# Identity products for TensorE in five of its waits, in a vision-transformer tower

## The chip, the cores and the metric

The kernel runs on one core of one Trainium2 chip. The metric is the time of one execution on the device in microseconds (us); the median of several runs is compared.

## The reference

Sixteen images of 3 x 96 x 96 go through a small tower, in float32. Each image becomes 36 patches and one class token of width 192, so there are 16 x 37 = 592 tokens. Four residual layers follow, each on a layer-normed input:

```
h = tokens(x)                                   # layernorm, 768 -> 192, layernorm, + positions
h = h + retention_attention(layernorm(h))       # 12 heads of 16, decay in place of softmax, gate, layernorm
h = h + gqa_and_moe(layernorm(h))               # causal attention, 12 query heads on 3 key heads of 64;
                                                # router: top 2 of 16 experts, each 192 -> 2*384 -> 192
h = h + bitlinear_attention(layernorm(h))       # rows rounded to int8, weights to -1, 0, 1; 12 heads of 16
h = h + gated_experts(layernorm(h))             # 8 experts of 128, top 2, and one shared expert
```

The third layer is a `bitlinear` before its attention and another one after it. Each of the two norms a row, scales it by 127 over its largest value, rounds it and multiplies it with ternary weights:

```
xq = clip(round(xn * scale), -128, 127) / scale          # scale = 127 / max|xn| of the row
wq = clip(round(w * wscale), -1, 1) / wscale              # wscale = 1 / mean|w|
```

## The kernel before

The tokens lie in six tiles of 111 rows (three images each), in two groups of three tiles (`g`). There is no scheduler: each engine has its own program, written by hand in the order in which it runs, and the engines meet by semaphores (`wait_ge`, `then_inc`). Each engine runs its instructions strictly in this order, so an instruction that waits holds all that stand behind it on its engine.

TensorE writes into four PSUM slots, `slot0` to `slot3`, of two banks of 512 float32 columns each. `take` hands them out in a ring: it makes TensorE wait until the reader of the slot's former contents is done (`freed_by` of that use), and returns the slot. All other engines find a slot by its key.

The places of the kernel that matter here, in order of time:

- **The router of the second layer.** TensorE computes `ranks` (L603, L606), VectorE turns them into positions of the tokens in blocks of 128 per expert (L1494 to L1533, which ends with `slots_found`), TensorE sums these into the list of the rows of each block (`slot_ids`, L617), and VectorE makes two index lists of it (L1537 to L1543, `slots_ready`). Behind that VectorE sums the absolute ternary weights (L1555, `tern_summed`) and TensorE adds these over the partitions (`tern_sum`, L624). Both products of TensorE stand behind a wait, and in the program the wait for the data comes ahead of `take`.
- **The expert blocks.** GpSimd gathers the rows of a block by an indirect DMA (L997). For each of 19 blocks TensorE turns them (L634), multiplies with the up weights (L645 and L650), and, one block later, with the down weights (L661). VectorE copies the result out (L1588, `block_out`), and GpSimd scatters it to memory (L1007). Behind the last block stands a branch (L680): six further blocks run when the router needs them, which it does not for these inputs.
- **The tokens' return.** When all scatters have landed, SyncE loads the rows back in the order of the tokens. VectorE adds them to `h` (L1648), norms and rounds them (L1622 to L1641, `quantised`), and `turn_ints(0, 0)` turns the rounded rows (L692) on TensorE. The scales (L702) and the projections (L712, L365) follow, and then the scores of the third layer (L722, L727). The second group is `turn_ints(1, 1)`.
- **The last projection.** Behind the attention of the third layer its result is rounded again, group by group: `turn_ints(0, 2)`, `project_out3(0)`, `turn_ints(1, 3)`, `project_out3(1)` (L692 and L365), and VectorE adds the result to `h` (L1727).
- **The fourth layer.** The rows are turned (L356), multiplied for the shared expert (L798), for its router (L365) and for the eight experts (L585, L596).

In line numbers of the profile, a helper's line stands for all that call it: L365 is every projection of rows, L356 every turn from rows to columns, L692 every turn of rounded rows.

Of the kernel before, what the change touches and what calls it, by code (L numbers as in the profile page):

```python
# [104 lines left out]
def vit_tower(nc, consts, patches, patch_cols, w_patch, ln1_gb, rows_e, pos_rows, cls_rows, slopes, wqk1, wv1, wo1, wg1, wg2,  # L105
              norm_cols, norm2_wide, wqk2, wv2, wout2, wrouter0, w_gate_up, w_down, w_tern, g_tern, w_gate1, gate_bias,
              w13, w2, out):
    with ExitStack() as ctx:
        S = Semaphores(nc, ctx)

        def sb(name, shape, dt=F32):
            return ctx.enter_context(nc.sbuf_tensor(name, shape, dt))
# [38 lines left out]
        ident_bf = sb("ident_bf", [128, 128], BF16)  # L151
# [139 lines left out]
        def group_tiles(g):  # L291
            return range(g * GROUP, (g + 1) * GROUP)
# [7 lines left out]
        def on_tiles(ap, n=GROUP):  # L300

            return ap.unsqueeze(1).to_broadcast([ap.shape[0], n, ap.shape[1]])
# [8 lines left out]
        def take(pe, key, *freed_by):  # L311

            n = ring["uses"] % RING
            for s, value in ring["freed"][n]:
                pe.wait_ge(S[s], value)
            ring["freed"][n] = list(freed_by)
            ring["uses"] += 1
            slot_of[key] = psum[n]
            return psum[n]
# [28 lines left out]
        def _(pe):  # L348
            mm, tr = nc.tensor.matmul, nc.tensor.transpose

            def rows_to_columns(src, g, key, ready, *freed_by):

                slot = take(pe, key, *freed_by)
                for c in range(2):
                    for i, t in enumerate(group_tiles(g)):
                        last = tr(slot[0:KH, c, i * ROWS:(i + 1) * ROWS], src[:, t, c * KH:(c + 1) * KH],  # L356
                                  ident[0:ROWS, 0:ROWS])
                last.then_inc(S[ready], 1)
# [13 lines left out]
            slot = take(pe, "embed_rows", ("bias_rows_ready", 1))  # L372
            for c in range(PCH):
                mm(slot[0:ROWS, 0, 0:E], ln1_sb[:, 1, c:c + 1].to_broadcast([128, ROWS]), wp_sb[:, c, :],
                   start=(c == 0), stop=(c == PCH - 1))
# [5 lines left out]
            for g in range(GROUPS):  # L381
                pe.wait_ge(S[f"patch_cols{g}"], 16)
                slot = take(pe, ("embed", g), ("embed_biased", g + 1))
                for i in range(GROUP):
                    for c in range(PCH):
                        last = mm(by_tile(slot)[:, i, :], patch_t[:, g, c, i * ROWS:(i + 1) * ROWS], wg_patch[:, c, :],
                                  start=(c == 0), stop=(c == PCH - 1))
# [6 lines left out]
            for g in range(GROUPS):  # L394
                pe.wait_ge(S["x_normed"], g + 1)
                rows_to_columns(xn, g, ("x0_t", g), "x_turned", ("x_t_ready", g + 1))
                pe.wait_ge(S["x_t_ready"], g + 1)
                for m in range(3):
                    slot = take(pe, ("qk1", g, m), ("qk1_silu", 3 * g + m + 1))
                    for b in range(2):  # L400
                        for c in range(2):
                            last = mm(slot[:, b, 0:COLS], wqk1_sb[:, c, b, m, :], x_t[:, c, gcols(g)],  # L402
                                      start=(c == 0), stop=(c == 1))
                    last.then_inc(S["qk1_done"], 1)
                project_rows(x_t, wv1_sb, g, ("v1", g), "v1_done", ("v1_silu", g + 1))
                slot = take(pe, ("g1", g), ("g1_copied", g + 1))
                for c in range(2):
                    last = mm(slot[0:KH, 0, 0:COLS], wg1_sb[:, c, :], x_t[:, c, gcols(g)], start=(c == 0), stop=(c == 1))
                last.then_inc(S["g1_done"], 1)
                pe.wait_ge(S["g1_copied"], g + 1)  # L410
                for u, parts in enumerate(((0, 1), (2,))):
                    slot = take(pe, ("gate1", g, u), ("gate1_tanh", 2 * g + u + 1))
                    for b, m in enumerate(parts):
                        last = mm(slot[:, b, 0:COLS], wg2_sb[:, m, :], g1_t[:, gcols(g)], start=True, stop=True)
                    last.then_inc(S["gate1_done"], 1)
# [61 lines left out]
            for g in range(GROUPS):  # L477
                pe.wait_ge(S["x_normed"], 2 + g + 1)
                rows_to_columns(xn, g, ("x1_t", g), "x_turned", ("x_t_ready", 2 + g + 1))
                if g == 0:  # L480
                    project_out1(1)
                pe.wait_ge(S["x_t_ready"], 2 + g + 1)
                for u in range(4):
                    project_qk2(g, u)
                    if u:
                        swap_qk2(g, u - 1)
                project_rows(x_t, wv2_sb, g, ("v2", g), "v2_done", ("v2_copied", g + 1))
                swap_qk2(g, 3)
# [84 lines left out]
            for g in range(GROUPS):  # L573
                pe.wait_ge(S["x_normed"], 4 + g + 1)
                rows_to_columns(xr, g, ("m_t", g), "x_turned", ("m_t_ready", g + 1))
                pe.wait_ge(S["m_t_ready"], g + 1)
                project_rows(m_t, wr0_sb, g, ("logits0", g), "logits0_done", ("logits0_copied", g + 1))
# [24 lines left out]
            slot = take(pe, "ranks", ("ranks_used", 1))  # L602
# [5 lines left out]
            last.then_inc(S["ranks_done"], 1)  # L608


            pe.wait_ge(S["slots_found"], 1)
            slot = take(pe, "slot_ids", ("slots_ready", 1))
            for k in range(2):
                for t in range(TILES):
                    rows = min(ROWS, TOKENS - t * ROWS)
                    n = k * TILES + t
# [2 lines left out]
            last.then_inc(S["slot_ids_done"], 1)  # L619


            pe.wait_ge(S["tern_summed"], 2)
            slot = take(pe, "tern_sum", ("tern_mean_ready", 1))
            mm(slot[:, 0, 0:2], ones[0:KH, :], tern_abs[:], start=True, stop=True).then_inc(S["tern_sum_done"], 1)  # L624

            def run_blocks(when):
# [57 lines left out]

            def turn_ints(g, n):

                pe.wait_ge(S["quantised"], n + 1)
                slot = take(pe, ("ints_t", n), ("ints_t_ready", n + 1))
                view = slot[:].bitcast(BF16)
                for c in range(2):  # L690
                    for i, t in enumerate(group_tiles(g)):
                        last = tr(view[0:KH, c, i * 112:i * 112 + ROWS], q_int[:, t, c * KH:(c + 1) * KH],  # L692
                                  ident_bf[0:ROWS, 0:ROWS])
                last.then_inc(S["ints_turned"], 1)

            def project_ints(g):
                turn_ints(g, g)

                slot = take(pe, ("dq", g), ("dq_ready", g + 1))
                for i, t in enumerate(group_tiles(g)):  # L700
                    pe.wait_ge(S["diag_ready"], t + 1)
                    last = mm(slot[:, 0, i * ROWS:(i + 1) * ROWS], ones[0:ROWS, :], diag[:, t % 2, :],  # L702
                              start=True, stop=True)
                    last.then_inc(S["dq_done"], 1)
                pe.wait_ge(S["tern_ready"], 1)
                pe.wait_ge(S["ints_t_ready"], g + 1)
                for m in range(3):
                    slot = take(pe, ("qk3", g, m), ("k3_scaled", 3 * g + m + 1), ("q3_copied", 3 * g + m + 1))
                    for b in range(2):
                        for c in range(2):  # L710
                            at = b * 384 + m * 128
                            last = mm(slot[:, b, 0:COLS], tern[:, c, at:at + 128], q_int_t[:, c, gcols(g)],  # L712
                                      start=(c == 0), stop=(c == 1))
                    last.then_inc(S["qk3_done"], 1)
                project_rows(q_int_t, tern[:, :, 768:960], g, ("v3", g), "v3_done", ("v3_scaled", g + 1))
# [58 lines left out]
            turn_back3(TILES - 2)  # L774
            turn_back3(TILES - 1)
            turn_ints(0, 2)
            project_out3(0)
            turn_ints(1, 3)
            project_out3(1)

# [9 lines left out]
            for g in range(GROUPS):  # L790
# [5 lines left out]
                for part in range(2):  # L796
                    for c in range(2):
                        last = mm(shared[part][:, g, 0:live_cols(g)], w13(0)(c, part), x_t[:, c, gcols(g, live_cols(g))],  # L798
                                  start=(c == 0), stop=(c == 1))
# [1122 lines left out]
```

## Time and profile before

| | |
|---|---|
| median of 3 runs | 456.94 us (456.88 to 457.56) |
| the profiled execution: its own time | 457.24 us |
| span of its instructions | 455.3 us |
| TensorE busy, matmuls / weight loads | 355.1 us (78%) / 280.6 us (62%) |
| VectorE, ScalarE, GpSimd busy | 238.6 us (52%), 117.9 us (26%), 87.4 us (19%) |
| mean granted clock of TensorE | 0.846 of full speed |

The last row is a mean over time. TensorE's clock has two levels in this trace, 1.2 GHz (shown as 0.50) and 2.4 GHz (shown as 1.00); a value between them is a stretch in which it changed. The profiled execution took 0.3 us more than the median of the runs, and 1.9 us of its time lie outside the span.

### The profile page before, as it was taken

The numbers are of one execution on the slowest core, as the hardware profiler recorded it, in microseconds if no ns is written. First come the engines' busy times: TensorE is split into PE (matmuls) and PEld (weight loads), VectorE is DVE, ScalarE is ACT, GpSimd is POOL, SyncE is SP. The second block draws the span as 40 slices with busy tenths as digits, with TensorE's granted clock in tenths as the row PEclk, the third lists the DMA queues.
The fourth block names the chain that finished last, engine by engine and source line by source line (L and its number), as shares of the span: only waits on it lengthen the run. The fifth ranks groups of instructions, "written<-read, shape, count | busy, mean of one in ns | idle before, by whom it ended". The sixth has DMA issues, their size and how long they took to land.

```text
span 455.3 us, 6744 instructions
## 1 busy us (share of the span) xinstructions
PE 355.1 (78%) x2515; PEld 280.6 (62%) x2515; DVE 238.6 (52%) x675; ACT 117.9 (26%) x340; POOL 87.4 (19%) x107
## 2 busy tenths in 40 slices
PE   5959975879979878841599999705798827999996
PEld 5936664746656546831499999604576614777774
DVE  1886067456365552457622222248688895264554
ACT  0143310112266661110232233102154401411000
POOL 0315002033410110030765542300000001000000
PEclk9969998679999997965599999955589965589999
DMA  8991000130000000550189993186000000000001
GB/s 273 316 244 42 0 3 1 39 116 2 1 0 2 1 1 1 183 190 0 49 246 345 305 302 120 38 190 135 0 1 2 1 0 1 1 0 1 0 2 40
DMA packets 24014, 36.40 MB, mean 80 GB/s; under 512 B 2940, under 2 KB 18764, under 8 KB 23980
## 3 DMA queue, kind: packets, MB, share of 16 engines
q1 hardware_dynamic: 22097, 31.55, 23.9%
q0 software_dynamic: 1824, 4.36, 3.0%
q8 instruction: 22, 0.36, 0.3%
q14 instruction: 13, 0.10, 0.1%
q10 hardware_dynamic: 58, 0.03, 0.0%
HBM read 32.92 MB, written 3.13 MB: 79 GB/s over the span
## 4 chain that ended last, share of the span: by engine, by line
PE 58%; DVE 21%; ACT 6%; DMA 5%; issue 5%; SPq 3%; POOL 1%; POOLq 0%; DVEq 0%
PE slot L585 8%; PE slot L645 6%; PE slot L661 5%; PE slot L465 5%; ACT area_e L1084 4%; PE slot L596 4%; DVE nmax L1407 4%; PE slot L650 4%; PE slot L402 4%; PE slot L365 4%; DMA wg_sb<-wg 3%; PE slot L548 3%; SPq L812 3%; PE slot L474 2%; PE slot L798 2%
## 5 line engine op out<-in xcount | busy, mean ns | idle before, releaser
L918 POOL TENSOR_TENSOR rstd<-var_eps,half_neg 111x3 f32<-111x3 f32 x20 | 17.3, 867 | 180.6 <-DVE var_eps L1258 89.5
L1581 DVE TENSOR_TENSOR area_c<-area_c,slot 128x384 f32<-128x384 f32 x19 | 10.5, 554 | 49.8 <-ACT area_c L1152 49.8
L585 PE MATMUL slot<-x_t,area_a 96*128 96x259 f32 (+1 forms) x128 | 36.5, 440 | 0.0
L585 PEld LDWEIGHTS slot<-x_t,area_a 96*128 96x128 f32 x128 | 25.1, 202 | 10.3 <-issue 3.2
L1084 ACT ACTIVATE area_e<-slot,nmax 111x111 f32<-111x111 f32 x72 | 24.3, 361 | 14.4 <-DVE nmax L1407 14.4
L997 POOL DMA_INDIRECT area_c<-xs_dram,area_d x19 | 21.3, 1123 | 24.9 <-issue 24.9
L1007 POOL DMA_INDIRECT ys_dram<-area_c,area_d x19 | 18.7, 985 | 31.5 <-DVE area_c L1588 31.2
L465 PE MATMUL slot<-x_t,wqk_sb 96*128 96x333 f32 x64 | 21.4, 487 | 4.1 <-DVE z L1267 3.1
L1603 DVE TENSOR_TENSOR area_c<-area_c,slot 128x333 f32<-128x333 f32 (+1 forms) x18 | 7.5, 460 | 30.8 <-PE slot L585 22.1
L692 PE MATMUL slot<-ident_bf,xn 111*96 111x111 bf16 x24 | 3.2, 305 | 25.1 <-DVE xn L1641 25.1
L1407 DVE TENSOR_REDUCE nmax<-slot 111x6 f32<-111x666 f32 x24 | 19.9, 833 | 5.0 <-PE slot L727 2.6
L596 PE MATMUL slot<-area_b,area_c 128*111 128x192 f32 (+1 forms) x108 | 20.1, 329 | 0.0
L465 PEld LDWEIGHTS slot<-x_t,wqk_sb 96*128 96x128 f32 x64 | 13.2, 209 | 11.2 <-DVE z L1267 3.6
L1140 ACT ACTIVATE area_c<-slot,norm_wide_sb 128x128 f32<-128x128 f32 x38 | 11.9, 364 | 30.9 <-PE slot L634 30.9
L1438 DVE TENSOR_TENSOR area_b<-slot,area_d 128x333 f32<-128x333 f32 x12 | 6.1, 505 | 25.7 <-ACT area_d L1095 15.9
L692 PEld LDWEIGHTS slot<-ident_bf,xn 111*96 111x96 bf16 x24 | 2.4, 193 | 26.1 <-DVE xn L1641 25.9
L402 PE MATMUL slot<-x_t,wqk_sb 96*128 96x333 f32 x48 | 17.1, 522 | 1.6 <-ACT x_t L1035 1.6
L645 PE MATMUL slot<-area_c,area_e 128*128 128x128 f32 x144 | 18.0, 275 | 0.0
L1334 DVE TENSOR_TENSOR area_e<-slot,decay 111x666 f32<-111x666 f32 x12 | 9.5, 843 | 16.2 <-PE slot L423 16.2
L596 PEld LDWEIGHTS slot<-area_b,area_c 128*111 128x111 f32 (+1 forms) x108 | 16.1, 165 | 3.1 <-issue 2.5
L1167 ACT ACTIVATE area_c<-slot 128x333 f32<-128x333 f32 (+1 forms) x18 | 6.5, 415 | 42.7 <-PE slot L585 41.8
L1152 ACT ACTIVATE area_c<-slot 128x384 f32<-128x384 f32 x19 | 9.3, 491 | 31.9 <-PE slot L650 31.9
(252 smaller groups left out, 796.6 us busy)
## 6 DMA issues: line engine op xcount, KB each, us to landing
area_e<-w_gate_up SPq DMA_DIRECT2D x12, 576.0 KB, 6.2
area_a<-w_gate_up SPq DMA_DIRECT2D x7, 576.0 KB, 5.6
area_e<-w_down SPq DMA_DIRECT2D x12, 288.0 KB, 4.9
area_a<-patches SPq DMA_DIRECT2D x6, 336.0 KB, 9.5
area_a<-w_down SPq DMA_DIRECT2D x7, 288.0 KB, 4.6
area_b<-patch_cols SPq DMA_DIRECT2D x2, 999.0 KB, 8.5
area_a<-w SPq DMA_DIRECT2D x2, 864.0 KB, 12.2
area_c<-ys_dram SPq DMA_DIRECT2D x4, 252.0 KB, 4.7
```

Of the source, the lines that this page charges most:

```text
L365: last = mm(by_tile(slot, w.shape[2])[:, i, :], lhs[:, c, tile_cols(t)], w[:, c, :], start=(c == 0), stop=(c == 1))
L402: last = mm(slot[:, b, 0:COLS], wqk1_sb[:, c, b, m, :], x_t[:, c, gcols(g)], start=(c == 0), stop=(c == 1))
L465: last = mm(slot[:, b, 0:COLS], wqk2_sb[:, c, 2 * u + b, :], x_t[:, c, gcols(g)], start=(c == 0), stop=(c == 1))
L585: last = mm(slot[:, g, 0:live_cols(g)], w(c, part), columns[:, c, gcols(g, live_cols(g))], start=(c == 0), stop=(c == 1))
L596: last = mm(by_tile(slot, rows=rows)[:, i, :], hid[:, n % 2, c, t * ROWS:t * ROWS + rows], down[:, c, :], start=(c == 0), stop=(c == piece ...
L645: mm(slot[:, side, m * BLOCK:(m + 1) * BLOCK], up_wide[n % HELD][:, at:at + 128], xb_t[:, n % 2, 0, :], start=(m == 0), stop=False, skip_g ...
L650: last = mm(slot[:, side, m * BLOCK:(m + 1) * BLOCK], up_tall[n % HELD][half, m * 128:(m + 1) * 128], xb_t[half, n % 2, 1, :], start=False ...
L661: last = mm(slot[:, 0, 0:E], hid_t[:, n % 2, c, :], down_w[n % HELD][:, c, :], start=(c == 0), stop=(c == 2))
L997: nc.gpsimd.indirect_dma_start(xb[:, n % XB, :], None, xs_dram, bass.IndirectOffsetOnAxis(ap=source_u[:, n:n + 1], axis=0)).then_inc(S[f"b ...
L1007: nc.gpsimd.indirect_dma_start(ys_dram, bass.IndirectOffsetOnAxis(ap=dest_u[:, n:n + 1], axis=0), yb[:, n % YB, :], None).then_inc(S[f"blo ...
L1084: last = fn(p_buf[:, (TILES + t) % PB, at, :], src[0:ROWS, b, i * ROWS:(i + 1) * ROWS], ACT.Exp, bias=nmax[:, t, at:at + 1], accum_out=rsu ...
L1407: return v.tensor_reduce(dst, src, AX.X, ALU.max, negate=True)
```

## The change

A helper `busy(slot, products)` multiplies the identity `ident_bf` (128 x 128, bfloat16) with itself, read four times side by side, so that one product writes all 512 columns of the second bank of a slot. Nothing reads these results: the products that follow in the same slot overwrite those columns that are used, with `start=True`.

In three places of the program the order becomes: `take`, `busy`, wait for the data, the old products. These places make five calls with products: 24 ahead of `slot_ids`, 14 ahead of `tern_sum`, 60 ahead of the turn after the tokens' return (`turn_ints(0, 0)`), and 8 each ahead of the two turns of the last projection (`turn_ints(0, 2)` and `turn_ints(1, 3)`). `turn_ints(1, 1)` gets none. That is 114 products in all.

```diff
             mm, tr = nc.tensor.matmul, nc.tensor.transpose
 
+            def busy(slot, products):
+
+                for _ in range(products):
+                    mm(slot[:, 1, :], ident_bf[:], on_tiles(ident_bf[:], 4), start=True, stop=True)
+
...
 
+            slot = take(pe, "slot_ids", ("slots_ready", 1))
+            busy(slot, 24)
             pe.wait_ge(S["slots_found"], 1)
-            slot = take(pe, "slot_ids", ("slots_ready", 1))
...
 
+            slot = take(pe, "tern_sum", ("tern_mean_ready", 1))
+            busy(slot, 14)
             pe.wait_ge(S["tern_summed"], 2)
-            slot = take(pe, "tern_sum", ("tern_mean_ready", 1))
...
             def turn_ints(g, n):
 
+                slot = take(pe, ("ints_t", n), ("ints_t_ready", n + 1))
+                busy(slot, {0: 60, 2: 8, 3: 8}.get(n, 0))
                 pe.wait_ge(S["quantised"], n + 1)
-                slot = take(pe, ("ints_t", n), ("ints_t_ready", n + 1))
```

The change touches TensorE's program alone. The line numbers of that program grow by five to eight behind the helper, and the products all carry the helper's line L354.

On TensorE, from the router's ranks to the first expert block, this stands before (a row gives the line, the operation, what it writes and reads, the size of the output, and how often it repeats; `area_d` holds the positions, `used_u` the number of further blocks):

```order
L606 MATMUL slot<-hot_bf,ones_bf 111x16
L617 MATMUL slot<-area_d 128x50 x12
L624 MATMUL slot<-tern_abs,ones 128x2
L342 TENSOR_LOAD used_u
L342 ISA x2
L634 MATMUL slot<-consts_sb,area_c 128x128 x4
L645 MATMUL slot<-area_c,area_a 128x128 x6
```

And this stands there now:

```order
L611 MATMUL slot<-hot_bf,ones_bf 111x16
L354 MATMUL slot<-ident_bf 128x512 x24
L623 MATMUL slot<-area_d 128x50 x12
L354 MATMUL slot<-ident_bf 128x512 x14
L631 MATMUL slot<-tern_abs,ones 128x2
L342 TENSOR_LOAD used_u
L342 ISA x2
L641 MATMUL slot<-consts_sb,area_c 128x128 x4
```

No old instruction has moved against another; 24 products stand between the ranks and the list, and 14 between the list and the sum of the ternary weights, which the load of `used_u` and the first turn of a block (L634, now L641) follow.

On TensorE, from the last expert block over the tokens' return to the first scores of the third layer, this stands before (`xn` holds the rounded rows):

```order
L661 MATMUL slot<-area_a,area_c 128x192 x3
L680 UNCONDITIONAL_BRANCH
L692 MATMUL slot<-ident_bf,xn 96x111 x6
L702 MATMUL slot<-area_d,ones 128x111 x3
L712 MATMUL slot<-area_d,tern 128x333 x12
L365 MATMUL slot<-tern,area_d 111x192 x6
```

And now:

```order
L668 MATMUL slot<-area_a,area_c 128x192 x3
L687 UNCONDITIONAL_BRANCH
L354 MATMUL slot<-ident_bf 128x512 x60
L700 MATMUL slot<-ident_bf,xn 96x111 x6
L710 MATMUL slot<-area_d,ones 128x111 x3
L720 MATMUL slot<-area_d,tern 128x333 x12
L370 MATMUL slot<-tern,area_d 111x192 x6
```

The 60 products stand behind the branch at the end of the blocks and ahead of the first turn of rounded rows.

## Rows read from the trace of the kernel before

**Rows 1.** The page's slices: 40 equal ones, in tenths.

```profile
PE   5959975879979878841599999705798827999996
PEclk9969998679999997965599999955589965589999
```

**Rows 2.** The waits of TensorE: us in total, times, longest.

```profile
PE slot L692 <- DVE xn L1641: 25.1, 3, 17.3
```

**Rows 3.** Stretches, TensorE alone: us, busy (instructions), granted clock, DMA.

```profile
97.20:103.80 6.60, 6.60 (x12) 0.51 0.00 0
...
222.30:226.90 4.60, 4.59 (x26) 0.50 0.19 56
227.10:229.00 1.90, 1.90 (x18) 1.00 0.61 101
...
293.20:295.20 2.00, 0.00 (x0) 1.00 0.17 57
295.40:297.00 1.60, 0.00 (x0) 0.50 0.15 47
```

**Rows 4.** The same view in stretches of 4 us.

```profile
108.00:112.00 4.00, 3.21 (x20) 1.00 0.02 6
112.00:116.00 4.00, 3.74 (x13) 1.00 0.00 0
...
168.00:172.00 4.00, 2.05 (x13) 1.00 0.02 4
172.00:176.00 4.00, 3.65 (x19) 0.55 0.00 0
```

**Rows 5.** TensorE in order of time: start, us, work [idle before, releaser].

```profile
97.19 4.72 PE L465 MATMUL slot<-x_t,wqk_sb 96*128 96x333 f32 x8 [3.05 <-DVE z L1267]
```

**Rows 6.** The chain that ended last, around 90 us: start, us, what.

```profile
88.53 4.48 PE slot L465 x16
```

**Rows 7.** All engines in order of time, router to first block.

```profile
205.92 0.80 PE L606 MATMUL slot<-hot_bf,ones_bf 111*111 111x96 bf16 x6
...
213.82 1.01 PE L617 MATMUL slot<-area_d 111*128 111x50 bf16 x12 [7.10 <-DVE area_d L1533]
...
217.75 1.21 POOL L997 DMA_INDIRECT area_c<-xs_dram,area_d  x1 [19.38 <-issue]
...
219.29 0.59 PE L624 MATMUL slot<-tern_abs,ones 96*128 96x2 f32 x2 [4.46 <-DVE tern_abs L1555]
...
221.08 0.69 PE L634 MATMUL slot<-consts_sb,area_c 128*128 128x128 f32 x2 [1.20 <-DMA area_c<-xs_dram,area_d]
...
222.31 0.69 PE L634 MATMUL slot<-consts_sb,area_c 128*128 128x128 f32 x2 [0.54 <-DMA area_c<-xs_dram,area_d]
```

**Rows 8.** The chain that ended last, in the blocks: first and steady.

```profile
223.00 2.56 PE slot L645 x12
...
231.12 1.34 PE slot L645 x12
```

**Rows 9.** All engines in order of time, around the tokens' return.

```profile
293.19 0.36 DVE L1588 COPY area_c<-slot 128x192 f32<-128x192 f32 x1 [0.93 <-PE slot L661]
...
310.50 0.79 PE L692 MATMUL slot<-ident_bf,xn 111*96 111x111 bf16 x6 [17.35 <-DVE xn L1641]
...
311.86 0.28 DVE L1662 TENSOR_SCALAR area_d<-consts_sb,amax 111x111 f32<-111x111 f32 x1 [0.96 <-PE slot L702]
...
312.75 3.55 PE L712 MATMUL slot<-area_d,tern 96*128 96x333 bf16 x12
...
317.57 1.33 DVE L1669 TENSOR_TENSOR area_c<-slot,area_d 128x333 f32<-128x333 f32 x3
```

**Rows 10.** All engines in order of time, second half of the last projection.

```profile
374.81 0.79 PE L692 MATMUL slot<-ident_bf,xn 111*96 111x111 bf16 x6 [2.99 <-DVE xn L1641]
...
376.47 1.21 PE L365 MATMUL slot<-tern,area_d 96*111 96x192 bf16 x6 [0.87 <-ACT area_d L1176]
...
379.03 1.06 DVE L1727 SCALAR_TENSOR_TENSOR h<-slot,amax,h 111x192 f32<-111x192 f32 x3
```

## The prediction

> **What bounds the kernel now.** I read the slices first [rows 1]. TensorE is the busiest engine, but the row of its clock has dips: in slices 19 and 20, 27 to 29, and 33 to 35 the granted clock stands near 0.5, the lower of its two levels (1.2 GHz), and the first slice of each has TensorE busy for 1, 0 and 2 tenths only. Then the waits: the longest is that of the turn of rounded rows, 17.3 us in one piece [rows 2], in which the scattered rows land, come back and are rounded. So a part of TensorE's work is done at half clock because it follows a wait, and the kernel's end depends on how much of that work is on the chain.
>
> The third view is short stretches with the clock beside them [rows 3]. After an idle start the clock rose only behind a long unbroken run of work: the blocks kept TensorE busy from 222.30 and it was at 0.50 until 226.90, and 1.00 from 227.10, so some 4.7 us. The longer case is 97.20 to 103.80: 6.60 us busy and 0.51. And it falls quickly: idle from 293.20, it was still 1.00 until 295.20 and 0.50 from 295.40, so 2.2 us or so. A fall needs no full pause either: from 168 to 172 TensorE worked 2.05 of 4 us, and the next 4 us have 0.55; from 108 to 112 it worked 3.21 of 4 us and the clock held [rows 4].
>
> **The price of one product.** The trace has no bfloat16 product of 512 columns. The nearest rows: 12 of 333 columns took 3.55 us at the lower level, 0.296 us each [rows 9], which by columns makes 0.45 us for 512; the tails in that figure make it high, so I take 0.44. One form of float32 stands at both levels: 8 in 4.72 us low [rows 5], 16 in 4.48 us high [rows 6], 0.59 against 0.28. Times 0.28/0.59 that is 0.21 us at the upper level. These two, 0.44 and 0.21, price all 114 products.
>
> **24 products ahead of the list.** They can start when the ranks end, at 205.92 + 0.80 = 206.72, and the list starts at 213.82 [rows 7]: 7.1 us of cover. They begin low. If the clock rises after 4.7 us, 11 are done and 13 x 0.21 = 2.7 us remain: end at 206.7 + 4.8 + 2.7 = 214.2, 0.4 late. If it rises after 6.6 us, 15 are done and 9 remain: end at 215.2, 1.4 late. If it rises a microsecond sooner than in rows 3, after 3.7 us (the ranks stand just ahead and may count for the run), 8 are done and 16 remain: end at 213.6, nothing late. Against that the 12 products of the list (1.01 us low) take 0.5 us high. VectorE, the gather on GpSimd (217.75) and the first block all hang on the list, so this goes straight onto the path: from -0.5 (no delay) to +0.9. I take -0.1, between no delay and 0.4 late.
>
> **14 products ahead of the ternary sum.** 14 x 0.21 = 2.9 us in a wait of 4.46 us [rows 7]. Hidden, if the clock is high; low they take 14 x 0.44 = 6.2 us, 1.7 too long. What they would have to buy is the start of the blocks. Behind them TensorE is idle for 1.5 us, works 0.3 (ternary sum), idles until the first turn 1.8 us after the sum's start, works 0.4, and waits again for the gather of the next block, 1.23 us after the first [rows 7]. From the end of the products to the unbroken run of the blocks that is about 4.4 us, with 0.7 us of work in it, sparser than the stretch 168 to 172 that lost the clock [rows 4]. So I expect the clock to fall before or just as the blocks start. Value: -0.1 for turns that still run high. Were it to hold, the blocks would save half of the 4.7 us that they now work low: -2.3. That size is checked by the first block, whose 12 products L645 took 2.56 us against 1.34 later [rows 8]. Both are ends for the range.
>
> **60 products after the blocks.** The last block's result is copied out from 293.19 to 293.55; then TensorE takes the branch, and its wait ends at 310.50 [rows 9]. What the branch costs TensorE isn't shown, since it waited behind it anyway; below by nothing, above by the 2 us in which the clock is still high. 60 x 0.21 = 12.6 us, so they end at 306.2 to 308.2. That leaves 2.3 to 4.3 us idle ahead of the turn, and an idle of about 2.2 us was enough at 293.2 [rows 3]. So the clock is low again at the turn or falls during the next microsecond. And the work that follows is covered: the projections run from 312.75 and VectorE, busy with the second group's rows, takes their results only from 317.57 [rows 9]. The one place where VectorE waits for TensorE here is the scales, 0.96 us (311.86); at the upper level half of the turn and of one product would be saved, 0.45. I take -0.1, ends 0 and -0.45.
>
> If the branch takes so long that the clock falls first, the products start low: 11 to 15 of them at 0.44 and the rest at 0.21 make 15 to 16 us, which end at 310.5 to 311.6 when started at 295.5. That is up to 1.1 us late on VectorE's path.
>
> **8 and 8 products in the last projection.** The first 8 follow work at the upper level and take 1.7 us in a wait of 4.8 us (25.1 less 17.3 and 2.99 [rows 2, 10]); by then the clock has fallen again or falls during the turn. The second 8 may run low: 3.5 us against 2.99 of wait [rows 10], 0.5 late. TensorE's result is ready at 376.47 + 1.21 = 377.68 and VectorE takes it at 379.03: 1.35 us of cover, so 0. If the cover were gone, 0.5. Behind that TensorE needs the rows that VectorE makes from 379.03 on, so it pauses again, and I expect the fourth layer to start low as before (slices 34 and 35 of rows 1). Value 0.
>
> **Sum.** -0.1 - 0.1 - 0.1 + 0 = -0.3 us. The profiled execution took 457.24; less 0.3 that is 456.9. It lay 0.3 over the median, so against the median I forecast 456.6.
>
> At one place the Trainium skill speaks for more. "TensorE: Matmul & The Clock Gate", section "Why this matters for your kernels", advises to leave no idle gaps over about 3 us between bursts of matmuls, since one such gap brings the clock down. By that advice the 60 products end too early, as in my sum. But none of the three gaps between the 14 products and the blocks is over 2 us, so by it the clock would hold there and the sum would be 2.2 us lower. The sparse stretch of rows 4 speaks against such a reading.
>
> **Rivals.**
> - *The clock holds into the blocks.* For it: no gap there is as long as the 2.2 us of rows 3, since the turns and the sum break it. Against it the sparse stretch of rows 4. It gives 456.6 - 2.2 = 454.4, since from the first to the last block TensorE is busy throughout (slices 21 to 25 of rows 1) and a start that is earlier moves all behind it. Chance 0.2. The skill's advice above would have it so.
> - *More comes back after the tokens' return.* If TensorE is still high at 310.5 and stays so or rises sooner than at present, the turn and the scales (-0.45) and a part of the scores and of the second group's turn run high. At present it works low in slices 28 and 29, 5 and 7 tenths of 11.4 us, so 13.7 us of work [rows 1]; the half of that, 6.8, would be saved if nothing covered it, and nothing if VectorE covered all. I price it near the lower end, 1.5, for the covered projections above, so with the 0.45 at 456.6 - 1.9 = 454.7. For it: the idle left may be only 2.3 us. Against it: the results of 312 to 317 are not awaited. Chance 0.14.
> - *Slower: the 24 products make the list late.* They stand ahead of the list on an engine that goes in order, at a clock that has been low for 7 us. It decides where the clock rises more than about 5.5 us after their start: then the delay is over the 0.5 us that the list gains, and at 6.6 us or later the list is 0.9 us late, net. With no rise at all, 24 x 0.44 = 10.6 us against 7.1, 3.5 late. With the 14 products then late in part as well, 457.9 (0.9 over the median, plus 0.1 to 0.5). Chance 0.24.
> - The products do nothing at all for the time is the forecast's own neighbour and not told apart from it.
>
> **How the numbers follow.** A measurement of this kernel can tell about 0.2% (0.9 us) from no change. The forecast, 0.42, lies within that: 455.9 to 457.4 is its own range. The two fast rivals together, 0.34, lie below 456.0; the slow one, 0.24, above 457.9. For 8 in 10 I reach to the fast rivals' 454.4 and to 458.6 above, which takes in a list 1.4 us late and part of the late turn; beyond lie both fast rivals at once and a clock that does not rise.
>
> **What would show it.** In the changed kernel's rows: the 24 products at 0.43 to 0.45 us until about 211 and at 0.21 behind; the list (now L623) at 213.8 to 214.5 in about 0.5 us; the clock at 0.5 again between 218 and 223, and the first block's up products in 2.5 us; the 60 products at 0.21, with 2 us or more idle behind them; the turn behind them (L700) at most 0.5 us earlier after the blocks' end than at present, 17.3 us; the fourth layer starting at half clock. The prediction is wrong if the first block runs in 1.3 us, if the list starts after 215, or if the 60 products start at 0.44 us.

## The result: slower, by far more than the range allowed

| | kernel before | changed kernel |
|---|---|---|
| median, first session (4 runs each) | 456.91 us (456.22 to 457.56) | 466.29 us (465.37 to 468.51) |
| ratio, 95% interval | | 1.021 (1.017 to 1.025) |
| median, a later session | 459.13 us (29 runs, 455.23 to 467.28) | 465.88 us (6 runs, 464.70 to 467.98), ratio 1.016 (1.011 to 1.020) |
| profiled execution: time / span | 457.24 / 455.3 us | 465.37 / 463.3 us |

I had forecast 456.6 and a range up to 458.6. In the later sessions the runs of one kernel lie 10 us and more apart; the ratios leave out runs more than 1.5% above the fastest of their kernel, while the medians and ranges hold all runs.

The slices of the changed kernel, in tenths, against [rows 1]:

```profile
PE   5958974979978879667999999695899856999996
...
PEclk9979997879989988859799999797556986589999
```

Slice 19 is up from 1 to 7 tenths (24 and 14 products) and slice 27 from 0 to 9 (60 products). But the clock, which was to gain, shows 5, 5 and 6 in slices 29 to 31, where before it had recovered by slice 30.

Against [rows 2], the waits of TensorE: the turns now wait 3.8 us in all instead of 25.1. A new wait has no releaser (the engine or transfer that ended it; the profile puts `issue` in its place); it stands ahead of the helper's line.

```profile
PE slot L354 <- issue: 3.9, 1, 3.9
PE slot L700 <- DVE xn L1649: 3.8, 2, 3.0
```

The router, in order of time on TensorE, against [rows 7]:

```profile
205.12 6.87 PE L354 MATMUL slot<-ident_bf 128*128 128x512 bf16 x24
212.30 0.78 PE L623 MATMUL slot<-area_d 111*128 111x50 bf16 x12 [0.30 <-DVE area_d L1541]
213.01 3.19 PE L354 MATMUL slot<-ident_bf 128*128 128x512 bf16 x14
217.55 0.38 PE L631 MATMUL slot<-tern_abs,ones 96*128 96x2 f32 x2 [1.34 <-DVE tern_abs L1563]
219.34 0.69 PE L641 MATMUL slot<-consts_sb,area_c 128*128 128x128 f32 x2 [1.42 <-DMA area_c<-xs_dram,area_d]
```

All of it is early by some 1.5 us against the kernel before, which comes from ahead of the router, where the program is the same. Within it, 24 products end in time and the list even waits for VectorE; from the list to the first block it is 7.04 us against 7.26.

The tokens' return, on TensorE and VectorE, against [rows 9]:

```profile
290.09 1.24 PE L668 MATMUL slot<-area_a,area_c 128*128 128x192 f32 x6
...
295.18 15.68 PE L354 MATMUL slot<-ident_bf 128*128 128x512 bf16 x60 [3.85 <-issue]
...
307.28 0.46 DVE L1649 TENSOR_SCALAR xn<-z 111x576 bf16<-111x576 f32 x1
...
310.70 0.46 PE L700 MATMUL slot<-ident_bf,xn 111*96 111x111 bf16 x6
...
311.47 0.28 DVE L1670 TENSOR_SCALAR area_d<-consts_sb,amax 111x111 f32<-111x111 f32 x1 [3.28 <-PE slot L710]
...
319.70 0.78 PE L730 MATMUL slot<-block_bf,ident_bf 111*111 111x333 bf16 x2 [5.22 <-DVE area_d L1682]
```

The rounded rows are there at 307.28 + 0.46 = 307.74. The 60 products end at 310.8 and the turn starts at 310.70, 3 us after its data; VectorE waits 3.28 us for the scales. From the last block's end (290.09 + 1.24 = 291.33) to the turn it is 19.4 us instead of 17.35.

Then stretches of TensorE alone: us, busy (instructions), granted clock, DMA. First the changed kernel:

```profile
209.00:211.90 2.90, 2.90 (x14) 1.00 0.00 0
...
219.00:225.00 6.00, 5.20 (x28) 0.50 0.23 68
...
290.00:293.00 3.00, 1.28 (x7) 1.00 0.12 41
294.00:295.00 1.00, 0.00 (x0) 0.50 0.01 2
295.20:300.00 4.80, 4.80 (x12) 0.50 0.76 209
301.00:310.60 9.60, 9.60 (x46) 1.00 1.13 221
...
320.00:332.00 12.00, 10.75 (x58) 0.50 0.00 1
333.00:345.00 12.00, 12.00 (x77) 0.50 0.00 1
345.00:353.00 8.00, 8.00 (x66) 0.50 0.00 1
355.00:360.00 5.00, 4.72 (x67) 1.00 0.02 3
```

And the kernel before, where the third layer's attention stands:

```profile
320.00:332.00 12.00, 10.66 (x56) 0.50 0.00 0
333.00:345.00 12.00, 10.98 (x140) 1.00 0.01 2
345.00:353.00 8.00, 6.80 (x100) 1.00 0.01 2
```

This is where the time went. Before, the clock rises within 332 to 333 and TensorE does 140 instructions in the next 12 us; changed, it does 77, because the clock stays at 1.2 GHz until past 353.

The work just ahead of that point is the same in both traces. These are the projections of the second group, first before, then changed:

```profile
327.74 1.27 PE L712 MATMUL slot<-area_d,tern 96*128 96x333 bf16 x4 [0.97 <-DVE area_e L1688]
329.29 2.41 PE L712 MATMUL slot<-area_d,tern 96*128 96x333 bf16 x8 [0.28 <-DVE area_e L1688]
```

```profile
327.35 1.27 PE L720 MATMUL slot<-area_d,tern 96*128 96x333 bf16 x4 [0.97 <-DVE area_e L1696]
328.90 2.40 PE L720 MATMUL slot<-area_d,tern 96*128 96x333 bf16 x8 [0.28 <-DVE area_e L1696]
```

They have the same lengths, the same pauses and the same low clock, and stand only 0.4 us apart in the two spans. Behind them the clock rose in one trace and not in the other. It rose in the trace of e2 below too, where they start at 326.56, earlier than in both. So neither the amount of work there nor how early or late it stands in the span tells the traces apart.

### The profile page after: what moved, and what is told of

Same layout as the page of the kernel before. It is cut to its first block, busy times and chain, and to the rows that moved or that the text cites. A ratio compares the mean times of both kernels' runs of the same rounds, so it can differ in the third digit from the quotient of the medians.

```text
span 463.3 us, 6968 instructions
## 1 busy us (share of the span) xinstructions
PE 390.0 (84%) x2629; PEld 297.2 (64%) x2629; DVE 239.8 (52%) x675; ACT 118.1 (25%) x340; POOL 86.9 (19%) x107
## 4 chain that ended last, share of the span: by engine, by line
PE 65%; DVE 19%; ACT 6%; issue 5%; DMA 2%; POOL 1%; SPq 0%; POOLq 0%; DVEq 0%
PE slot L590 8%; PE slot L652 6%; PE slot L668 5%; PE slot L470 4%; ACT area_e L1092 4%; PE slot L601 4%; PE slot L657 4%; PE slot L370 3%; PE slot L407 3%; PE slot L354 3%; PE slot L553 3%; PE slot L735 3%; DVE nmax L1415 3%; PE slot L479 2%; DVE stats L1252 2%
## 5 line engine op out<-in xcount | busy, mean ns | idle before, releaser
L590 PE MATMUL slot<-x_t,area_a 96*128 96x259 f32 (+1 forms) x128 | 37.0, 445 | 0.0
L354 PE MATMUL slot<-ident_bf 128*128 128x512 bf16 x114 | 30.8, 435 | 3.9 <-issue 3.9
L590 PEld LDWEIGHTS slot<-x_t,area_a 96*128 96x128 f32 x128 | 25.4, 204 | 10.5 <-issue 3.4
L354 PEld LDWEIGHTS slot<-ident_bf 128*128 128x128 bf16 x114 | 12.1, 109 | 20.2 <-issue 10.5
L652 PE MATMUL slot<-area_c,area_e 128*128 128x128 f32 x144 | 18.0, 275 | 0.0
```

Source lines behind the costliest of these rows:

```text
L354: mm(slot[:, 1, :], ident_bf[:], on_tiles(ident_bf[:], 4), start=True, stop=True)
L590: last = mm(slot[:, g, 0:live_cols(g)], w(c, part), columns[:, c, gcols(g, live_cols(g))], start=(c == 0), stop=(c == 1))
L652: mm(slot[:, side, m * BLOCK:(m + 1) * BLOCK], up_wide[n % HELD][:, at:at + 128], xb_t[:, n % 2, 0, :], start=(m == 0), stop=False, skip_g ...
```

## The stages, by trace

Since an engine early by 1 us says little, I cut every profiled execution at the same points on TensorE: the start of the list and of the first block, the end of the last block, and the starts of the first turn of rounded rows, the first scores of the third layer, the first turn of the last projection, the first turn of the fourth layer and its first expert (L585, now L590), and the end of the span. The table holds the differences in us, each from two such points of the trace; the last column is that execution's own time.

| kernel | list to block | last block to turn | turn to scores | attention | last projection | layer 4 to experts | rest | time |
|---|---|---|---|---|---|---|---|---|
| before | 7.26 | 17.35 | 9.59 | 48.85 | 10.28 | 16.90 | 59.2 | 457.24 |
| changed | 7.04 | 19.37 | 9.00 | 56.83 | 10.28 | 16.90 | 59.6 | 465.37 |
| changed, second trace (e5) | 7.05 | 19.44 | 9.00 | 56.81 | 10.28 | 16.90 | 60.1 | 465.96 |
| e1, without the 60 | 7.04 | 16.95 | 9.60 | 56.20 | 10.28 | 13.05 | 57.1 | 458.10 |
| e2, only the 60 | 7.25 | 17.60 | 9.07 | 48.99 | 10.19 | 16.90 | 59.2 | 456.24 |
| e3, 30 for 60 | 7.06 | 16.57 | 9.59 | 56.29 | 10.29 | 16.90 | 59.4 | 462.16 |
| e4, late, no products | 7.28 | 20.25 | 9.60 | 56.25 | 10.28 | 13.04 | 58.1 | 460.37 |
| e6, only 24 and 14 | 7.04 | 16.93 | 9.59 | 56.33 | 10.19 | 16.91 | 59.2 | 462.47 |
| e7, end filled | 7.24 | 18.85 | 9.59 | 56.34 | 10.24 | 10.14 | 57.1 | 455.45 |
| e8, attention filled | 7.27 | 16.85 | 9.52 | 48.11 | 10.19 | 12.08 | 58.4 | 449.81 |
| e9, 70 for 60 | 7.16 | 21.51 | 9.01 | 57.39 | 10.28 | 12.28 | 58.5 | 462.80 |
| e10, 46 for 60 | 7.19 | 16.85 | 9.03 | 56.30 | 10.29 | 16.91 | 59.4 | 463.26 |
| e11, both filled | 7.26 | 17.02 | 9.52 | 45.52 | 10.24 | 10.14 | 58.4 | 445.51 |
| e12, changed and attention filled | 7.05 | 19.42 | 8.93 | 53.55 | 10.28 | 16.90 | 59.5 | 463.29 |

Leaving out the kernels e7, e8, e11 and e12, which fill these stages with products of their own, two stages have two values each: the attention 49 or 56 to 57 us, and the start of the fourth layer 16.9 or 12 to 13 us. Of the 8.0 us by which the changed span is longer, the attention makes +8.0, the late turn +2.0 and the rest +0.4; the faster projections give back 0.6, the router 0.2, the blocks 0.1, and 1.5 come from ahead of the router. Each row is one execution. That of before has the short attention; e3, e6 and e10, whose medians are within 2.3 us of that of before, were caught with both stages long.

## The experiments

Each kernel ran 6 to 14 times beside the kernel before on the same chip. Each of the three sessions had another chip, and the median of before was 459.97 us beside e1 to e4 (32 runs, one of them disturbed at 1793.11), 459.13 beside e5 to e8 (29) and 458.25 beside e9 to e12 (11). A kernel is therefore best compared with the kernel before of its own session: by medians of all runs, the changed kernel is 6.8 us over it (e5).

**e1, the changed kernel without the 60.**

```diff
-                busy(slot, {0: 60, 2: 8, 3: 8}.get(n, 0))
+                busy(slot, {2: 8, 3: 8}.get(n, 0))
```

> The changed kernel without its 60 products after the tokens' return; the 24, 14, 8 and 8 stay. Theory (the 60 products do the harm, because they end 3 us after the rounded rows are there and everything behind stands at another place against the clock's steps): about 456.6, the blocks 0.3 us earlier, the turn of rounded rows 17.3 us after the last block, the clock up at or soon after 332 in the attention of the third layer. Rival (the 24 and 14 products by themselves shift the later work so that the clock stays low in the attention): 463 to 465, with the attention low until about 350.

Measured 457.07 us (9 runs, 454.91 to 463.54), ratio 0.992 (0.988 to 0.995). This is 2.9 us under its kernel before, where the changed kernel is 6.8 over, so with the other products in place the 60 make nearly 10 us, across two sessions. But its profiled execution has the attention low as well, at 56.2 us, and is fast only by the fourth layer (13.05). So a low attention doesn't need the 60.

**e2, the kernel before with the 60 alone.** (24, 14, 8 and 8 taken out.)

> The kernel before with the 60 products alone. Theory: nearly all of the harm is here, 465 to 467; the products start 3.9 us after the last block's end at the low clock, take 15.7 us and end 2 us or more after the rounded rows. Rival (24 and 14 needed): 459, the 2 us of lateness alone.

Measured 457.74 us (12 runs, 452.00 to 461.15), ratio 0.991 (0.986 to 0.995). My theory fell: alone, the 60 do no harm, not even the rival's 2 us of lateness. The trace shows what is different in it:

```profile
293.11 1.47 PE L354 MATMUL slot<-ident_bf 128*128 128x512 bf16 x6 [0.87 <-DVE area_c L1594]
296.49 11.81 PE L354 MATMUL slot<-ident_bf 128*128 128x512 bf16 x54 [1.91 <-issue]
309.84 0.50 PE L698 MATMUL slot<-ident_bf,xn 111*96 111x111 bf16 x6 [1.54 <-DVE xn L1647]
```

Here six products run 0.87 us after the last block, then comes a pause of 1.91, and all 60 are at the upper level and end 1.54 us ahead of the rows. In each of the five traced kernels with 24, 14 and products in this place (changed, e3, e9, e10, e12) the pause stands in one piece of 3.85 to 4.07 us ahead of the first product, the clock has fallen in it, and the first 8 to 12 products run at 0.43 us each. The pause has no releaser in the trace. It lies behind the branch, and what differs is the place of the products in TensorE's program, 38 products later or not.

The traces speak for the fetching of instructions. Within the pause a 16 KB packet of instructions comes in on queue 8. This is that queue (packets, MB, share of 16 engines) from 292.65 to 293.70 of the changed kernel, and from 294.10 to 295.10 of e2:

```profile
q8 instruction: 1, 0.02, 5.2%
```

```profile
q8 instruction: 1, 0.02, 5.5%
```

The products start (e2: go on) 1.4 to 1.6 us after this packet has ended, in all seven traces with a pause in this place (the five kernels, the second trace of the changed one, and e2). Such packets also come where TensorE does not pause (22 in the whole trace of before), the profile doesn't say which engine the queue feeds, and no run changed the branch alone, so the cause of the pause stays a reading.

**e3, 30 products in place of 60.**

> The changed kernel with 30 products in place of 60. They start 3.9 us after the last block, run low for about 5 us and end about 4 us ahead of the rounded rows, so nothing is late. Theory (harm by lateness and what it shifts): about 456.6, as without any. Rival (the products harm by being there, by what they do to the clock and not by lateness): over 460.

Measured 458.39 us (12 runs: 454.25 to 462.69, and one disturbed at 1873.93), ratio 0.994 (0.990 to 0.997). Nothing is late (turn after 16.57 us) and the kernel is not slower: 1.6 us under its kernel before. The expected 456.6 was reckoned from the first session, in which that kernel took 456.9. The profiled execution, at 462.16, is one with the attention low.

**e4, lateness without products.** VectorE works 2.1 us more ahead of the rounding:

```diff
+                if g == 0:
+                    for _ in range(2):
+                        after(v.tensor_scalar(wt_sb[:, 0, :], wt_sb[:, 0, :], 1.0, None, ALU.mult))
+                        after(v.tensor_scalar(wt_sb[:, 1, 0:400], wt_sb[:, 1, 0:400], 1.0, None, ALU.mult))
                 quantise(g, g, rstd[:, RMS_TERN, gt(g)])
```

> The kernel before, no products at all; VectorE instead does four superfluous multiplications by one on a tile no longer used (about 2.1 us) ahead of the rounding of the first group's rows, so that the turn is as late as in the changed kernel. It computes the same outputs. Theory (the lateness moves the work against the clock's steps, and the lost clock in the attention is its consequence): 464 to 467, far more than the 2.1 us put in, with the attention at half clock until 345 or later. Rival (lateness costs only itself, the clock is lost by the products): 459.0.

Measured 460.59 us (12 runs, 453.08 to 468.48), ratio 0.992 (0.984 to 1.000), which rests on only two of the twelve runs. The turn is even 0.9 us later than in the changed kernel (20.25 us), and the profiled execution has the attention low, but the median is only 0.6 us over that of before. So lateness alone doesn't make the loss of the changed kernel. The runs lie 15.4 us apart, against 9.9 of the kernel before beside them.

**e5, the changed kernel again.**

> The changed kernel itself again, with many runs beside many of the kernel before, since the first runs of each kernel agree within 3 us but the first experiments showed runs of one kernel 10 us apart. Theory A (the loss lies in where the work happens to stand against the clock's steps): the runs spread, some near 457 where the attention of the third layer gets the high clock at its start and some at 464 to 468 where it doesn't; the median is 1 to 5 us over that of the kernel before. Theory B (the 60 products cost the same in each run): all runs lie 8 to 10 us over the kernel before.

Measured 465.88 us, all six within 464.70 to 467.98, ratio 1.016 (1.011 to 1.020). Neither theory holds: the runs don't spread as A has it, and the median is 6.8 us over that of before, less than the 8 to 10 of B. And e2 shows that the 60 by themselves cost nothing. Both traces of this kernel have both stages at their long value (56.8 and 16.9), and ten of ten runs in two sessions lie at 464.7 or more. A run of the kernel before gets there now and then (3 of its 29 runs on that chip lie over 464).

**e6, only the 24 and 14.**

> The kernel before with the 24 and 14 products of the router alone. By the prediction's sum the blocks start 0 to 0.5 us earlier and the clock falls again ahead of them: within 1 us of the kernel before in the median. Rival: the clock holds into the blocks in some runs, and they are 2 us faster.

Measured 458.75 us (12 runs, 453.29 to 464.52), ratio 0.994 (0.990 to 0.997), median 0.4 us under before: as the sum had it. In its trace the clock is down again when the blocks start.

**e7, the end filled densely.** 16 and 10 products ahead of the last two turns, and new ones behind them, of which this is the pattern:

```diff
+                slot = take(pe, ("attn3", g), ("h3_ready", g + 1))
+                busy(slot, 3)
                 pe.wait_ge(S["ints_t_ready"], 2 + g + 1)
...
+                slot = take(pe, ("x4_t", g), ("x_t_ready", 4 + g + 1))
+                busy(slot, (6, 0)[g])
                 pe.wait_ge(S["x_normed"], 6 + g + 1)
...
+                if g == 0:
+                    busy(shared[1], 3)
                 pe.wait_ge(S["x_t_ready"], 4 + g + 1)
```

> The kernel before with products only from the last projection on, but denser: 16 and 10 ahead of its two turns, 3 ahead of each projection, 6 and 3 in the first turn and shared products of the fourth layer. If keeping the clock needs gaps that are filled nearly to the end, the fourth layer now starts at full clock, its first 20 us shrink to some 12, and the kernel takes 450 to 453 where before takes 459 to 460. Rival: the remaining gaps still bring the clock down and nothing is gained, or the products are late: 459 to 461.

Measured 455.63 us (14 runs, 447.96 to 458.32), 3.5 less than before in the median, where I had expected 450 to 453. The ratio, 0.977 (0.972 to 0.982), rests on the three fastest runs, at 448 to 449; the other eleven lie at 454.9 to 458.3. The profiled execution is one of these and has the attention low (56.34). The stage shrank from 16.9 to 10.1 us, since the shared expert's products, 4.78 us before, run at full clock. First before, then e7:

```profile
381.44 4.78 PE L798 MATMUL slot<-x_t,area_a 96*128 96x333 f32 x8 [0.90 <-ACT x_t L1035]
```

```profile
386.93 0.81 PE L354 MATMUL slot<-ident_bf 128*128 128x512 bf16 x3
387.91 2.51 PE L818 MATMUL slot<-x_t,area_a 96*128 96x333 f32 x8 [0.16 <-ACT x_t L1055]
```

The changed kernel's 8 and 8 bought none of this. Its clock was low at 380 and again at 386 to 388, and the same products took 4.78 us:

```profile
371.61 1.89 PE L354 MATMUL slot<-ident_bf 128*128 128x512 bf16 x8
...
378.44 3.16 PE L354 MATMUL slot<-ident_bf 128*128 128x512 bf16 x8
382.40 0.49 PE L700 MATMUL slot<-ident_bf,xn 111*96 111x111 bf16 x6 [0.80 <-DVE xn L1649]
...
389.03 4.78 PE L806 MATMUL slot<-x_t,area_a 96*128 96x333 f32 x8 [0.90 <-ACT x_t L1043]
```

**e8, the attention's start filled.** 4 products in the slot of the first scores, whose waits move behind them, and 6 behind the scales of the second group, which are these:

```diff
                     last.then_inc(S["dq_done"], 1)
+                if g == 1:
+                    busy(slot, 6)
```

> The kernel before with products only ahead of the first scores of the third layer (4) and behind the second group's scales (6). Theory (the spread of the kernel's runs comes from whether the clock rises at the start of this attention): the slow group of runs, 464 to 467, is gone, and the rest is 0 to 2 us faster. Rival (the products are late when the clock is low): 1 to 3 us slower.

Measured 455.54 us (12 runs, 449.81 to 458.40), ratio 0.993 (0.989 to 0.996), 3.6 less than before in the median. No run is over 458.4; of before, 3 of 29 lie over 464, too few to say that this group is gone. In the trace, the fastest of the twelve runs, the clock rises in the dense run that the six products make with the projections (L720 behind them), some 4 us sooner than in the trace of before.

**e9, 70 products in place of 60.**

> The changed kernel with 70 products in place of 60, so that the turn of the rounded rows is 2.2 us later still. Theory (the attention of the third layer stays low because its dense projections fall across two steps of the clock, and they would fall into one again 2 us later): in spite of the greater lateness the attention rises at its start and the kernel takes 460 to 463, faster than the changed kernel's 465.9. Rival (lateness adds up, and the low attention has another cause): 468.

Measured 462.24 us (6 runs, 461.36 to 469.18), ratio 1.010 (1.006 to 1.014). The turn is 2.1 us later still (21.51), but the kernel is 4.0 us over its kernel before where the changed one is 6.8 over, so lateness doesn't add up as the rival had it. (The two ratios are of different sessions and their intervals overlap, so that 70 is faster than 60 is not sure.) But my mechanism missed its place: the attention is low here too, 57.39, and it is the fourth layer that took its short value, 12.28 for 16.90, and the rest 58.5 for 60.1.

**e10, 46 products.**

> The changed kernel with 46 products in place of 60: they end when the rounded rows are there, so nothing is late and the turn and the first projections run at the high clock. Theory: the 2.0 us of lateness is gone; the attention is high in some runs and low in others, median 455 to 461. Rival (60 and 46 do the same harm): 464 or more.

Measured 460.53 us (6 runs, 455.04 to 464.09), ratio 1.001 (0.995 to 1.007). The turn follows 16.85 us after the last block: the lateness of the changed kernel is gone, the median is 2.3 us over its kernel before instead of 6.8, and the profiled execution (463.26) still has both stages long.

**e12, the changed kernel with the attention filled.** (The edit of e8 on top.)

> The changed kernel with all its products, and 4 more ahead of the first scores and 6 behind the second scales. Theory (most of the changed kernel's loss is the low clock in that attention, the rest the 2 us that the 60 are late): the attention rises before 332 and the kernel takes 458 to 461 instead of 465.9. Rival (the low attention isn't on the path, or the loss is elsewhere): over 464.

Measured 455.10 us (6 runs, 453.96 to 463.29), ratio 0.994 (0.989 to 0.998): ten products more bring the changed kernel from 6.8 us over its kernel before to 3.2 us under it. On the kernel before the same ten bring 3.6 (e8), so they undo the changed kernel's loss and more; this speaks for the low attention as most of the loss. Four runs lie at 454 to 455.2 and two at 461 and 463. The profiled execution is the slower of these two; in it the clock is up at 330 and falls once more at 336:

```profile
320.00:325.00 5.00, 5.00 (x31) 0.50 0.02 3
326.00:333.00 7.00, 7.00 (x45) 0.79 0.00 0
333.00:345.00 12.00, 11.21 (x93) 0.61 0.01 1
345.00:353.00 8.00, 8.00 (x65) 0.51 0.00 1
```

**e11, both fillings, none of the five waits' own counts.**

> The kernel before with the products of both fillings (last projection and fourth layer; first scores and second scales of the third layer) and without the five waits' own counts. Theory: the two gains add, since they lie in different stages: the kernel before less 3.5 and 3.6 in the median, 450 to 453 where before takes 459, and the spread between runs is half of before's. Rival: the early part undoes the later (less than 5 us gained).

Measured 445.97 us, all six within 445.51 to 446.84, ratio 0.975 (0.971 to 0.979): 12.3 us less than before in the median, more than the 3.5 and 3.6 together, and the spread of before (5.8 us beside it on the same chip) is down to 1.3. The attention is the shortest of all traces, and the start of the fourth layer as short as in e7:

```profile
320.00:325.00 5.00, 4.81 (x37) 0.69 0.00 0
326.00:333.00 7.00, 6.21 (x62) 1.00 0.01 2
333.00:345.00 12.00, 10.79 (x148) 1.00 0.01 2
...
375.00:385.00 10.00, 8.66 (x56) 1.00 0.00 0
386.00:390.00 4.00, 4.00 (x12) 0.59 0.03 6
391.00:401.00 10.00, 10.00 (x47) 1.00 0.00 0
```

## Why the prediction was wrong, step by step

- **The price of a product** held. At the lower level one product starts 0.43 us after the other (forecast 0.44), and 46 run in 9.60 us at the upper (0.21, forecast 0.21).
- **24 products ahead of the list** held: they end in 6.87 us and delay nothing; the list took 0.78 us, not 0.5. The clock rose within 208 to 209, 3.1 us after they began, sooner than the 3.7 that was the shortest case I allowed; seven of them had run at 0.43 us.
- **14 products** held: 3.19 us for 2.9, clock at 0.50 from 219, and the blocks start low: their first 12 products of L645 (now L652) take 2.56 us as before. The rival that the clock holds into the blocks did not happen in any trace. The clock fell with no single gap over 2 us (1.34 and 1.42 in the rows above); read as a sufficient rule, the advice of the Trainium skill (TensorE: Matmul & The Clock Gate, "Why this matters for your kernels") to leave no gap over about 3 us does not agree with this row, and the measurement decides.
- **60 products: the step that failed first.** I bounded the branch by "the 2 us in which the clock is still high". It cost 3.85 us, so the products started low at 295.18 and ended 3 us after their data. I had the low start as a case, 15 to 16 us long (15.68 measured) and "up to 1.1 us late", but gave it no term in the sum. It came out later for two reasons: the start was 3.85 us after the block's end and not the 2.3 of that case, and the rows came sooner by 0.9 us after the block's end than in the trace of before. Net cost in this stage: 2.0 us, less 0.6 for projections that ran high.
- **8 and 8 products** held: nothing gained, nothing late. The fourth layer starts at half clock.
- **The sum: the step that failed by size.** It let all behind the five waits move rigidly, with the clock of the trace of before. The attention took 8.0 us more. In the trace of before the clock rose at 332 to 333, behind the projections of the second group. In the changed kernel the same projections were not followed by a rise, and the next came over 20 us later, past 353. I saw that stage only as a place of gain, in the second rival, and gave it no price on the other side.
- **The slow rival** named the list as the late one. It was not; the turn was.
- **What a measurement can tell** was put at 0.9 us from the first three runs. In the later sessions runs of the kernel before lie 6 to 12 us apart, so one trace of it could not stand for all.

The harm needs the parts together. Against the kernel before of their own sessions the medians are -2.9 us without the 60, -2.2 with the 60 alone, -0.4 with the 24 and 14 alone, and, with all the others in place, -1.6 for 30, +2.3 for 46, +6.8 for 60 and +4.0 for 70.

What stays open is why none of the ten runs of the changed kernel was faster than 464.7 us. Kernels with parts of it miss the attention's rise in the execution traced (e1, e3, e6, e10), and lateness alone costs 0.6 us in the median (e4). A fixed shift between its work and the moments at which the clock can change would do it, and 70 in place of 60 changing which stage is short (e9) fits that; but e9's attention stayed low against what I expected of it, so the alignment is a reading, not shown.

## What to carry to other kernels

Where a kernel's clock has two levels, one stage can have two times, as the attention here (49 or 56 us): cut several executions into stages before you price an edit, and give every stage that follows a wait the price of its other level. Work put into a wait has to be timed by when the engine really resumes (here 3.9 us after a branch, which its own idle time had hidden) and at the lower level. Idle products were worth placing here where they made a dense stretch whole ahead of long work: ten at the attention's start and some forty from the last projection on bought 12.3 us, while waits that were filled in part, with pauses behind them, bought nothing.

## What the runs showed of the hardware

- Busy is not enough for the clock. In the changed kernel TensorE was busy for 12.00 of 12 us (333 to 345) with scores of 32 rows and turns of 111 columns, at 0.50 throughout. In e11 the clock fell in 386 to 390 while TensorE was busy for 4.00 of 4 us, 1.6 us after the last of 24 products of 8 columns each. In e7 the same products were followed by no fall, so that they cause it is not shown.
- A pause without a releaser of 3.85 to 4.07 us stood behind the branch in five kernels. In e2, which has no products ahead of the blocks, the idle times there were 0.87 us, put down to VectorE, and 1.91 us without a releaser. A 16 KB packet of instructions ended 1.4 to 1.6 us ahead of where the products started or went on.
